# Taking one gate's activation ten slots earlier in a scan-bound mixer

### Which function is being tuned?

```python
xr = x @ W_in.T
x_ssm, res = (xr[..., :inner], xr[..., inner:])
...
x_conv = jax.nn.silu(jnp.transpose(xc, (0, 2, 1)) + conv_b)   # xc: causal convolution, 4 taps
delta = jax.nn.softplus(x_conv)
A = -jnp.exp(A_log)
A_d = jnp.exp(delta[..., None] * A)
Bx = x_conv * x_conv
def step(h, inp):
    a_t, bx_t, c_t = inp
    h = a_t * h + bx_t[..., None]
    y = c_t * jnp.sum(h, axis=-1)
    return (h, y)
...
y = y_ssm * jax.nn.silu(res) + D * x_conv
return y @ W_out.T
```

### What does the change do?

The entry of slot 35 in SILU, which took only the second unit's gate, is gone, and that gate is now taken at slot 25, between the same two table loads as the third unit's convolution. The copies of the second unit's gate projection move from slots 25, 25, 26, 27 to 24, 24, 25, 25, so that they are done by then; TensorE's issue of these projections follows from the same table. The work is otherwise the same.

```diff
-    SILU = {9: ((0,), 1), 25: ((), 2), 35: ((1,), None), 40: ((2,), 3), 58: ((3,), 4)}
+    SILU = {9: ((0,), 1), 25: ((1,), 2), 40: ((2,), 3), 58: ((3,), 4)}
...
         ("res", 2): (28, 29, 30, 30),
         ("ssm", 0): (-17, -17, -16, -16),
-        ("res", 1): (25, 25, 26, 27),
+        ("res", 1): (24, 24, 25, 25),
         ("conv", 0): (-15, -12, -12, -11),
```

### What did one profiled run look like?

The page is one execution under the profiler, slowest core; times in us unless marked ns, Lnnn a source line. Parts: engine busy times, 40 slices in busy tenths (PEclk is TensorE's granted clock), DMA queues, the critical chain, the costliest instruction groups (busy, mean ns, idle before and its releaser), DMA issues. The chain is left out here.

```text
span 3597.6 us, 29658 instructions
## 1 busy us (share of the span) xinstructions
PE 2647.2 (74%) x9556; PEld 1475.0 (41%) x9556; DVE 3112.8 (87%) x2764; ACT 2070.2 (58%) x2171; POOL 1332.3 (37%) x903
## 2 busy tenths in 40 slices
PE   5203878899889889988978988997899676025556
PEld 4202433354346345434534643453354354014444
DVE  7996489999999999999999999999999959963334
ACT  6101568876877877687777768778667632011111
POOL 0003254437245344634634453461111100045665
PEclk8556889999999899999989999999999787557778
DMA  8103377788678878867877886787676686012221
GB/s 331 62 0 121 82 160 177 153 181 183 150 162 169 182 158 177 186 150 164 171 170 171 175 197 131 168 181 157 129 146 124 127 249 220 0 46 69 81 77 66
DMA packets 124568, 521.98 MB, mean 145 GB/s; under 512 B 19753, under 2 KB 55271, under 8 KB 80416
## 3 DMA queue, kind: packets, MB, share of 16 engines
q0 software_dynamic: 76704, 397.27, 53.1%
q1 hardware_dynamic: 47744, 123.29, 9.4%
HBM read 137.94 MB, written 102.77 MB: 67 GB/s over the span
## 5 line engine op out<-in xcount | busy, mean ns | idle before, releaser
L1258 DVE TENSOR_TENSOR_SCAN state<-state,drive 128x2048 f32<-128x2048 f32 x512 | 2224.3, 4403 | 54.9 <-ACT state L1464 54.6
L1464 ACT ACTIVATE state<-delta,neg_a 128x2048 f32<-128x2048 f32 x512 | 1019.8, 2006 | 228.0 <-DMA delta<-xc 90.5
L1715 PE MATMUL ps_states<-state,ident 128*128 128x512 f32 x1792 | 846.6, 617 | 87.9 <-DMA state<-state 74.6
L1139 POOL DMA_DIRECT2D state<-state x255 | 233.6, 916 | 1304.5 <-DVE state L1258 1289.5
L1617 PE MATMUL ps_proj<-x1t,w_in 128*128 128x512 f32 x1024 | 500.4, 632 | 86.0 <-ACT res L1413 29.3
L1715 PEld LDWEIGHTS ps_states<-state,ident 128*128 128x128 f32 x1792 | 346.0, 199 | 486.4 <-issue 380.3
L1633 PE MATMUL ps_proj<-conv_in,tap 128*128 128x512 f32 x1024 | 491.8, 632 | 53.7 <-ACT conv_in L1377 32.8
L1068 POOL DMA_INDIRECT picked<-normed_rows,slot_now x112 | 356.4, 3182 | 100.6 <-PE ps_rows L1598 56.1
L1084 POOL DMA_INDIRECT x<-routed_rows,row_now x112 | 344.9, 3079 | 34.6 <-issue 34.6
L1617 PEld LDWEIGHTS ps_proj<-x1t,w_in 128*128 128x128 f32 x1024 | 201.1, 201 | 363.8 <-issue 265.5
L1633 PEld LDWEIGHTS ps_proj<-conv_in,tap 128*128 128x128 f32 x1024 | 204.9, 203 | 321.8 <-issue 282.8
(11 more groups left out here) (323 smaller groups left out, 3061.7 us busy)
## 6 DMA issues: line engine op xcount, KB each, us to landing
state<-state POOLq DMA_DIRECT2D x255, 1024.0 KB
delta<-xc POOLq DMA_DIRECT2D x24, 1024.0 KB
normed_rows<-rows_in SPq DMA_DIRECT2D x8, 2048.0 KB
x_rows<-x SPq DMA_DIRECT2D x16, 1024.0 KB, 7.6
rows_in<-in_x SPq DMA_DIRECT2D x7, 2048.0 KB
expert<-in_experts SPq DMA_DIRECT2D x56, 256.0 KB
routed_rows<-routed SPq DMA_DIRECT2D x112, 128.0 KB
x<-in_x POOLq DMA_DIRECT2D x14, 1024.0 KB, 9.3
```

The costliest lines, as they stand in the source:

```text
L1139: nc.gpsimd.dma_start(out=state[held(q)][:], in_=state[held(q - 1)][:], accum_op=ALU.add).then_inc(pair_landed(b, q // 2)[0], 16)
L1258: nc.vector.tensor_tensor_scan(state[held(q)][:], state[held(q)][:], drive[j % 2][:], 0.0, ALU.mult, ALU.add).then_inc(state_ready, 1)
L1464: nc.scalar.activation(state[held(q)][:], delta[j % 2][:], ACT.Exp, scale=g.neg_a[:, j, n:n + 1]).then_inc(decay_ready, 1)
L1715: mm = nc.tensor.matmul(ps_sum[c][:], g.ident[:], state[held(q)][:, c * CH:(c + 1) * CH], start=(opening and n == 1), stop=(n == N - 1))
```

### How long did it take before?

| | |
|---|---|
| time, median of 3 | 3597.12 us (3594.16 to 3600.07) |
| profiled execution, its time | 3599.17 us |
| its span | 3597.6 us |
| VectorE busy | 3112.8 us (87%) |
| TensorE busy | 2647.2 us (74%) |
| ScalarE busy | 2070.2 us (58%) |
| GpSimd busy | 1332.3 us (37%) |
| scans (L1258), 512 | 2224.3 us, 4403 ns each |
| decays (L1464), 512 | 1019.8 us, 2006 ns each |
| gate activations (L1418), 24 + 8 | 45.9 + 15.3 us |
| table loads ahead of them (L1418), 32 | 41.1 us, 1283 ns each |

### What was expected?

The prediction took VectorE to set the pace inside the mixer, its 512 scans alone taking 2224 us. Its terms, 25 us plus 6 us less 8 us, sum to +23 us, about 3620; it predicted 3619 us, range 3606 to 3632.

### Faster or slower?

New time over old: 1.0061, so slower.

The changed kernel takes 3620.76 us (median of 9 runs, 3609.7 to 3625.79) against 3596.72 us of the kernel before in all its runs (10): a ratio of 1.0061, 95% interval 1.0047 to 1.0076, about +22 us. The profiled span is 3621.5 us.

The account below looks back on a forecast made before the run.

Parts of the forecast that it names:

- The first step: First unit's combine after scan 22: two chunks ahead of the last output projection delay it 3.5 us, no slack, 7 x 3.5 = 25 us.
- The second step: Slots 25 and 26: fuller ScalarE makes the decay about 5.5 us later, scan 26 4.3, 3.5 already paid: 0.8 x 8 = 6 us.
- The third step: Slot 35: activation and two table loads gone, about 4.5 us of ScalarE; gives back 1 us a batch, 8 us.
- the first term: The 25 us charged for the first unit's combine, delayed 3.5 us in each of seven batches.
- The way to the other side: Slots 31 to 36: a VectorE 3.5 us later finds transfers and ScalarE's backlog done; about 3592 us; faster given 0.06.

### Why was the prediction right in sum, and where its terms were not?

**What the time was.** The forecast was 3619 us (its terms add up to 3620), in a range of 3606 to 3632; measured were 3620.76 us, 1.0061 times the kernel before (1.0047 to 1.0076).

**The cause.** Moving the copies of the second unit's gate projection to slot 24 puts two of its chunks, 3.59 us of matmuls, ahead of the previous batch's last output projection in TensorE's queue, which the first unit's combine on VectorE waits for. Its seven waits grow from 12.0 to 38.1 us. With only the copies moved the kernel took 3622.42 us, ratio 1.0069 (1.0042 to 1.0097), and those waits were 38.4 us; with one chunk moved 3610.39 us, 1.0031 (1.0016 to 1.0046), and 23.8 us; with the whole change, but the output projection issued ahead of the two chunks, 3596.74 us, 0.9998 (0.9983 to 1.0012), and 12.8 us. The gate's activation has no measurable part in it.

The Trainium skill, in "TensorE: Matmul & The Clock Gate", Part 3, Measured speedup vs the span model, states that matmuls start and end in program order, without reordering; this case's trace agrees: the first matmul of the output projection starts at 1777.71, as the two chunks, issued from 1774.28 on, end.

**The first step, right.** The prediction priced two chunks ahead of the output projection at 3.5 us a batch, from three chunks in 5.31 us, 25 us in all, with no slack behind them. The waits grew by 26.1 us, 3.7 us each. That this delay is paid in full was assumed, and that it came true was in part luck, as the same assumption failed four slots later. The reason was found only afterwards. When scan 23 has ended, GpSimd issues the transfer that adds up the states of slots 22 and 23, and more behind it. From there the DMA engines are 96 to 97% busy at 210 to 211 GB/s for 36.3 to 36.7 us, until the step (softplus of the convolution) that the third unit's decays read has landed for slot 32. This length was nearly the same in the five kernels compared, the two before and after the change among them. What delays scan 23 delays the start of that stretch, and the batch with it: 3.65 us of dead time put on VectorE between the combine and scan 23 cost 3618.27 us against 3593.82, ratio 1.0065 (1.0048 to 1.0082).

**The second step, wrong in what it costs.** The prediction charged the fuller slot 25 on ScalarE with 0.8 us at scan 26 in each of eight batches, 6 us. The wait appeared, 0.60 us in the batch shown. But a wait at that place costs next to nothing up to 4 us. With the whole change, but the output projection issued ahead of the two chunks, it was 4.0 us in each of seven batches and the time was that of the kernel before. In the kernel before, 3.63 us of dead time put on VectorE after scan 25 gave a ratio of 1.0010 (1.0000 to 1.0019), at most some 7 us for 25 us of dead time. It lies inside the stretch of transfers, and VectorE would otherwise have waited at slots 31 to 35 for what hangs on the step's landing. Only in the last batch, which has no such wait, did the traces show it paid, 4 to 5 us once. The wait was sized about right (0.6 us for 0.8); the step failed by taking VectorE for the bound at every slot because it is busy for 87% of the span. The Trainium skill, in "Perfetto Trace Analysis", Optimization Strategy, says that a kernel can have several regimes in which the most-contended engine changes; the traces here agree: in the changed kernel the DMA engines are held back by VectorE for the 11 us ahead of scan 23's end (DMA share 0.21), and by the reading above they bind for the next 36 (0.96).

**The third step, wrong.** The prediction gave back 8 us for the activation and two table loads gone from slot 35. With that work taken out of the kernel before, the gate used without its silu, it took 3596.8 us, ratio 1.0004 (0.9991 to 1.0017): nothing measurable, and at most some 3 us of gain. In the kernel before, VectorE's wait behind this work, at slot 36, was only 0.24 us in the batch shown. And with the work gone ScalarE did not go on sooner by its 4.5 us: its next decay waited 2.4 to 4.9 us for the transfer of a pair of slots, in every batch. The step failed by pricing ScalarE's time at a slot where a transfer ends nearly as late. The two wrong terms, +6 and -8 us, nearly cancelled; the sum held because the first term was nearly all of it.

**The way to the other side.** The prediction named as its strongest rival that the waits at slots 31 to 36 would take the delay up. That mechanism exists and is worth about 4 us a batch, but only for a delay behind scan 23. The combine's delay lies ahead of it, and in the changed kernel the wait at slot 31, for the m_rstd that ScalarE computes behind the decay of slot 32, was still 2.06 us in the batch shown and 12.5 us in all, against 2.09 and 13.3 before.

**What stays open.** That the DMA engines bind in the stretch is read from their share and from its constant length; no run took transfers out of it, and none tells which of them fill it. Among the runs of the changed kernel, those with a mean granted clock of 0.854 to 0.857 took 3609.7 to 3615.3 us, those with 0.844 to 0.846 took 3620.7 to 3625.8 us; why, and whether the clock is cause or consequence, no run here tells.

### What carries over to other kernels?

In an engine's in-order queue, ask what stands behind the work that you move up, not only whether the work is ready: here two chunks of 1.8 us needed by nobody at that time held up a projection that another engine waited for, and issuing that one first cost nothing. And before pricing a microsecond, find the stretch that it falls in: look for an interval whose length stays the same from kernel to kernel (here from a transfer's issue to a landing, 36.4 us), since here a delay ahead of it was paid in full and one inside it was free in six batches of seven, on the same engine and three slots apart.

### What did the runs show of the hardware?

With the chunks moved up, TensorE runs out of work that it may start: the next chunk goes into the PSUM bank that ScalarE empties at slot 27, and TensorE waits 8.12 us for that copy. Its clock falls. Timeline of TensorE in the changed kernel, then the window around it:

```profile
1791.56 1.88 PE L1617 MATMUL ps_proj<-x1t,w_in 128*128 128x512 f32 x4
1801.56 3.78 PE L1617 MATMUL ps_proj<-x1t,w_in 128*128 128x512 f32 x4 [8.12 <-ACT conv_in L1377]
```

```profile
1797.46:1805.46 8.00, 3.90 (x5) 1.84 (x6) 8.00 (x2) 7.83 (x6) 7.40 (x6) 0.50 0.88 177
```

After 8.12 us idle the same four matmuls take 3.78 instead of 1.88 us, at a granted clock of 0.50, its 1.2 GHz level, where it was 1.00 before the idle time. The Trainium skill, in "TensorE: Matmul & The Clock Gate", Part 1, has 1.2 GHz as the clock of an idle array; this trace agrees. It did not decide the time: with TensorE's order changed the same hole of 8.12 us and the same 3.78 us stood in the trace, and the time was that of the kernel before.
